# Stack transfers cut into plain 8- and 24-row copies, expert weights loaded expert by expert later in the kernel

## The diff under test

`stack_q` issues PARTS = 3 transfers of 24 rows, each a plain copy of the same 24 source rows, where it issued one of 72 rows with a broadcast. `stack_k` issues 9 transfers of 8 rows where it issued three of 24 rows with a broadcast. The bytes and the destinations are the same; the waits of PE count 9 and 3 increments of 16 instead of 3 and 1. `load_experts` becomes `load_expert(e)`: three transfers of 128 KB (gate, up and down of one expert; the ninth is the shared expert), issued behind the row maxima of steps 5 to 13 instead of all behind step 0. In all there are 27 weight transfers instead of 20, each from one contiguous matrix. Empty lines at the top of the file are dropped, so line numbers shift.

```diff
+EXPERT_LOADS_AT = 5
...
                 rows = parts_dram[0, b].rearrange("a (o d h) t -> o (a d) h t", o=1, d=HD)[:, :, heads, :]
-                sp.dma_start(q_stack[0:STACK, b % 2, heads, :].rearrange("p h t -> p (h t)"),
-                             rows.rearrange("o p h t -> o p (h t)").to_broadcast(
-                                 [PARTS, PARTS * HD, (heads.stop - heads.start) * BLK])).then_inc(stacked, 16)
+                for r in range(PARTS):
+                    sp.dma_start(q_stack[r * PARTS * HD:(r + 1) * PARTS * HD, b % 2, heads, :].rearrange("p h t -> p (h t)"),
+                                 rows.rearrange("o p h t -> (o p) (h t)")).then_inc(stacked, 16)
...
                 for r in range(PARTS):
-                    rows = parts_dram[1, b, r].rearrange("(o d h) t -> o d h t", o=1, d=HD)[:, :, heads, :]
-                    sp.dma_start(k_stack[r * PARTS * HD:(r + 1) * PARTS * HD, b, heads, :].rearrange("p h t -> p (h t)"),
-                                 rows.rearrange("o d h t -> o d (h t)").to_broadcast(
-                                     [PARTS, HD, (heads.stop - heads.start) * BLK])).then_inc(stacked, 16)
-
-            def load_experts():
-
-                for half, (w, s) in enumerate(((w_gate, s_gate), (w_up, s_up))):
-                    columns = slice(half * FF, (half + 1) * FF)
-                    sp.dma_start(w_gu[:, 0:E, columns], w.rearrange("e d f -> d e f")).then_inc(moe_loaded, 16)
-                    sp.dma_start(w_gu[:, E, columns], s).then_inc(moe_loaded, 16)
-                for e in range(E):
-                    sp.dma_start(wd[:, e, :, :], w_down[e].rearrange("(c p) d -> p c d", p=P)).then_inc(moe_loaded, 16)
-                sp.dma_start(wd[:, E, :, :], s_down.rearrange("(c p) d -> p c d", p=P)).then_inc(moe_loaded, 16)
+                    rows = parts_dram[1, b, r].rearrange("(d h) t -> d h t", d=HD)[:, heads, :].rearrange("d h t -> d (h t)")
+                    for a in range(PARTS):
+                        at = (r * PARTS + a) * HD
+                        sp.dma_start(k_stack[at:at + HD, b, heads, :].rearrange("p h t -> p (h t)"), rows).then_inc(stacked, 16)
+
+            def load_expert(e):
+
+                for half, (w, shared) in enumerate(((w_gate, s_gate), (w_up, s_up))):
+                    sp.dma_start(w_gu[:, e, half * FF:(half + 1) * FF], w[e] if e < E else shared).then_inc(moe_loaded, 16)
+                sp.dma_start(wd[:, e, :, :], (w_down[e] if e < E else s_down).rearrange("(c p) d -> p c d", p=P)
+                             ).then_inc(moe_loaded, 16)
...
                     if s == 0:
                         stack_q(1, slice(0, H), q_stacked[1])
                         stack_k(1, slice(0, H), k_stacked[1])
-                        load_experts()
+                    if EXPERT_LOADS_AT <= s < EXPERT_LOADS_AT + NE:
+                        load_expert(s - EXPERT_LOADS_AT)
...
-                        pe.wait_ge(k_stacked[c], STACKED * PARTS)
-                        pe.wait_ge(q_stacked[B], STACKED + (CLEARED if B >= 2 else 0))
+                        pe.wait_ge(k_stacked[c], STACKED * PARTS * PARTS)
+                        pe.wait_ge(q_stacked[B], STACKED * PARTS + (CLEARED if B >= 2 else 0))
...
-                        pe.wait_ge(moe_loaded, 16 * (4 + NE))
+                        pe.wait_ge(moe_loaded, 16 * 3 * NE)
```

More of the change, by code:

```diff
@@ L1242, in _ @@
                     if B == 0 and g == 0 and t == 0:
-                        pe.wait_ge(first_k_stacked, STACKED * PARTS)
-                        pe.wait_ge(first_q_stacked, STACKED)
+                        pe.wait_ge(first_k_stacked, STACKED * PARTS * PARTS)
+                        pe.wait_ge(first_q_stacked, STACKED * PARTS)
                     elif g == (1 if B == 0 else 0) and t == 0:
-                        pe.wait_ge(k_stacked[c], STACKED * PARTS)
-                        pe.wait_ge(q_stacked[B], STACKED + (CLEARED if B >= 2 else 0))
+                        pe.wait_ge(k_stacked[c], STACKED * PARTS * PARTS)
+                        pe.wait_ge(q_stacked[B], STACKED * PARTS + (CLEARED if B >= 2 else 0))
                     for i in range(2):
```

## The computation

```python
q, k, v = (proj(W, b) for W, b in ((Wq, bq), (Wk, bk), (Wv, bv)))      # 16 heads x 8
p  = softmax(where(causal, -inf, q @ k.T / sqrt(8)))
x1 = layernorm(x + (p @ v) @ Wo.T + bo)
logits = x1 @ router_w.T
xs  = x1 * sigmoid(max(logits))                                        # the token's best expert
moe = (silu(xs @ gate[e]) * (xs @ up[e])) @ down[e]                    # e = argmax(logits)
out = layernorm(x1 + moe + (silu(x1 @ s_gate) * (x1 @ s_up)) @ s_down)
```

## Baseline

| | us |
|---|---|
| time, median of 3 runs | 677.12 (675.03 to 679.25) |
| span of the profiled execution, first to last instruction | 662.1 |
| PE busy | 559.1 (84%) |
| DVE busy | 468.2 (71%) |
| ACT busy | 356.9 (54%) |
| POOL busy | 151.3 (23%) |

### One profiled run, no edit

The page is one execution under the profiler, slowest core; times in us unless marked ns, Lnnn a source line. Parts: engine busy times, 40 slices in busy tenths (PEclk is TensorE's granted clock), DMA queues, the critical chain, the costliest instruction groups (busy, mean ns, idle before and its releaser), DMA issues.

```text
span 662.1 us, 10390 instructions
## 1 busy us (share of the span) xinstructions
PE 559.1 (84%) x3497; PEld 237.3 (36%) x3497; DVE 468.2 (71%) x765; ACT 356.9 (54%) x803; POOL 151.3 (23%) x267
## 2 busy tenths in 40 slices
PE   6244812999976999999999999999999899999890
PEld 3122401343422333344333333333333323665360
DVE  6933810789974898888888888788885333676674
ACT  2000301566551777767777777776778797332250
POOL 9600210221211022020101010110101325425453
PEclk9755765899995999999999999999999999999996
DMA  3221453000210000211000000000000101222133
GB/s 87 76 116 51 123 126 108 2 2 1 94 81 21 2 2 1 70 82 47 1 2 0 2 2 1 2 1 1 2 1 2 35 25 29 59 41 60 33 65 91
DMA packets 22204, 25.61 MB, mean 39 GB/s; under 512 B 2282, under 2 KB 20658, under 8 KB 21570
## 3 DMA queue, kind: packets, MB, share of 16 engines
q1 hardware_dynamic: 20192, 21.67, 10.2%
q0 software_dynamic: 1536, 3.15, 2.5%
q10 hardware_dynamic: 424, 0.13, 0.1%
HBM read 17.44 MB, written 7.21 MB: 37 GB/s over the span
## 4 chain that ended last, share of the span: by engine, by line
PE 67%; DVE 9%; SPq 7%; DMA 6%; issue 4%; POOL 3%; ACT 1%; POOLq 0%; DVEq 0%; ACTq 0%
PE out_ps L1291 20%; PE ring_ps L1274 17%; PE score_ps L1250 17%; SPq L619 5%; DMA k_stack<-parts_dram 4%; DVE part_max L986 3%; PE score_ps L1380 2%; PE score_ps L1253 2%; PE ring_ps L1397 1%; PE ring_ps L1300 1%; DVE qk_parts L965 1%; POOL k_stack L809 1%; DVE qk_parts L967 1%; PE score_ps L1332 1%; SPq L610 1%
## 5 line engine op out<-in xcount | busy, mean ns | idle before, releaser
L986 DVE TENSOR_REDUCE part_max<-score_ps 128x2 f32<-128x1024 f32 (+3 forms) x320 | 327.7, 1062 | 115.3 <-PE score_ps L1253 82.7
L863 ACT ACTIVATE probs<-ring_ps 128x512 f32<-128x512 f32 (+3 forms) x611 | 285.1, 537 | 157.0 <-PE ring_ps L1274 154.8
L1250 PE MATMUL score_ps<-k_stack,q_stack 96*128 96x512 bf16 (+3 forms) x640 | 183.7, 366 | 41.3 <-DMA k_stack<-parts_dram 29.2
L1274 PE MATMUL ring_ps<-q_stack,k_stack 96*128 96x512 bf16 (+3 forms) x611 | 173.5, 354 | 28.1 <-DMA q_stack<-max_rows 26.4
L1291 PE MATMUL out_ps<-probs,v_aug 128*32 128x512 f32 (+3 forms) x1280 | 153.5, 552 | 3.7 <-POOL probs L730 3.2
L1250 PEld LDWEIGHTS score_ps<-k_stack,q_stack 96*128 96x128 bf16 x640 | 60.9, 102 | 131.7 <-issue 58.8
L1274 PEld LDWEIGHTS ring_ps<-q_stack,k_stack 96*128 96x128 bf16 x611 | 52.6, 99 | 141.9 <-ACT probs L863 69.8
L730 POOL TENSOR_SCALAR_AFFINE_SELECT probs<-probs 128x512 f32<-128x512 f32 x64 | 40.6, 634 | 189.5 <-ACT probs L863 189.2
L1253 PE MATMUL score_ps<-mask_qk,ident_bf 128*128 128x128 bf16 x256 | 56.8, 241 | 0.0
L1291 PEld LDWEIGHTS out_ps<-probs,v_aug 128*32 128x32 f32 x1280 | 25.5, 109 | 49.7 <-issue 24.2
L741 POOL CAST max_parts<-row_max 128x16 bf16<-128x16 f32 x48 | 9.4, 196 | 146.1 <-DVE row_max L994 144.1
(11 more groups left out here) (179 smaller groups left out, 427.4 us busy)
## 6 DMA issues: line engine op xcount, KB each, us to landing
q_stack<-parts_dram SPq DMA_DIRECT2D x3, 1152.0 KB
k_stack<-parts_dram SPq DMA_DIRECT2D x9, 384.0 KB
parts_dram<-qk_parts SPq DMA_DIRECT2D x8, 384.0 KB, 2.5
sorted_dram<-q_stack SPq DMA_DIRECT2D x30, 64.0 KB, 1.5
x_sb<-in_L_attn_x_dram SPq DMA_DIRECT2D x4, 256.0 KB, 5.1
w_gu<-n_L_ffn_expert_gate_dram SPq DMA_DIRECT2D x1, 1024.0 KB, 26.6
w_gu<-in_L_ffn_expert_up_dram SPq DMA_DIRECT2D x1, 1024.0 KB, 11.7
wd<-n_L_ffn_expert_down_dram SPq DMA_DIRECT2D x8, 128.0 KB, 3.3
```

Of the source, the lines that this page charges most:

```text
L863: act.activation(probs[:, n % RING, 0:w], bank(it)[:, 0:w], ACT.Exp, scale=SCALE).then_inc(probs_ready, 1)
L986: dve.tensor_reduce(out=part_max[:, s % 2, t, 2 * hp:2 * hp + 2, c], in_=score_ps[:, m % 2, :, 0:w], axis=AX.X, op=ALU.max).then_inc(score ...
L1250: last = mm(score_ps[:, m % 2, i, 0:w], q_stack[0:KROWS, B % 2, h, t * P:(t + 1) * P], k_stack[0:KROWS, c, h, 0:w], start=True, stop=c < B)
L1274: mm(bank(it)[:, 0:w], k_stack[0:KROWS, j // TPB, h, j % TPB * P:(j % TPB + 1) * P], q_stack[0:KROWS, B % 2, h, skip:BLK], start=True, sto ...
```

## On the chip

Run time went down by 6.9%.

The changed kernel takes 630.9 us (median of 4 runs, 628.2 to 632.1) against 677.4 us before (675.0 to 679.3): a ratio of 0.9315, 95% interval 0.9281 to 0.9349. The forecast was 617 with a range of 609 to 632, so the gain is 46.5 us where 60 were expected. The time lies in the range, but not in the 611 to 621 that the prediction gave its main case.

A forecast was written before the change was run, and what follows sets the result against it. Bound by four PE holes, from stacks limited to three engines and SP held up in weight loads before row maxima; 16.9 + 27.0 + 8.9 + 7 = 60 us gained, giving 617 us, range 609 to 632.

The forecast's parts named there:

- main case: Whole kernel: the holes go and PE's clock rises behind them; 611 to 621 us, chance 0.62.
- Rivals 2 and 3: Stack transfers: still over three engines, 658 us, chance 0.06; or a block over one engine, about 760 us, chance 0.03.
- its own sign: Profile after: the prediction is wrong if issues cost over 0.8 us or PE waits for the stacks again.
- rival 1: Early attention steps: the stalls go but PE's clock stays at half; 621 to 632 us, chance 0.25.
- first and second hole: PE's waits for block 0's k stack, before steps 0 and 1: step 1 starts at 41.2 us, 16.9 us gained.
- third hole: PE's wait for step 1's row maxima: maxima and stacks come about 8 us early, 27.0 us gained.
- fourth hole: PE's wait at the first scores on block 2, for its k stack: goes whole, 8.9 us gained.
- clock behind the holes: PE's half clock after the holes rises once idle time before goes: 7 us counted, bounds 0 and 12.
- Second hole: Rest of block 0's stacks, before step 1: by data at 214 GB/s over eight engines, landed by 39.4 us.
- first hole: PE's wait for step 0's first scores: k data there at 34.3 us against 35.9, bounds 32.9 and 36.0.
- Cost nothing: Weight loads behind the row maxima of steps 5 to 13: SP's idle time covers their issues, no time added.
- The rule against splitting: Skill's advice to coalesce small transfers: paid in turn, the stack before step 1 would land some 15 us later.

The follow-up runs named there:

- the control: The kernel before, unchanged, run and profiled again: 679.4 us, ratio 1.0012, profiled span 676.5 us.
- the two parts run alone: Two runs against the kernel before: only the weight loads moved, 663.6 us; only the stack transfers split, 648.7 us.
- whole-stacks run: Changed kernel with each part written to DRAM three times and each stack one plain transfer of 72 rows: 619.8 us.
- step 4: Changed kernel with q's rows on every third partition, k's on every fourth (ninth transfer neighbouring); values not the reference's: 622.2 us.
- step 8: Changed kernel with q's rows on every third partition, k's on every eighth (ninth transfer neighbouring); values not the reference's: 625.8 us.
- steps 4 and 1: Changed kernel with q's rows on every third partition, k's on every fourth (622.2 us) or on neighbouring ones (629.3 us); values not the reference's.
- step 3: Changed kernel with each stack transfer, of q and k alike, writing every third partition, products the same: 625.4 us.

## Afterwards

### Why the prediction was right and where it was wrong

**Right: what bounded the kernel, and what the change does to it.** Three engines under the broadcast, and SP held up before the row maxima: the two parts run alone each take their share out of the holes, the stacks go out 12 to a block, and the weights behind steps 5 to 13 cost SP 0.42 to 0.49 us an issue in time in which it would wait anyway. Rivals 2 and 3 did not happen. By its own sign the prediction was wrong all the same: PE waited for the stacks again, for a reason that no rival names. That 630.9 still lies in the range is luck in part: it lies in the stretch above 621, which was kept for rival 1 and so for another cause; the sum's own low ends gave 629. Issue costs, the widest unknown, were at the cheap end (0.33 for k, 0.37 to 0.48 for q's first ones).

**The terms.** The same instruction of PE in the control and in the changed kernel tells what was won up to there. The control's rows, beside those of the changed kernel's timeline above:

```profile
58.10 0.27 PE L1250 MATMUL score_ps<-k_stack,q_stack 96*128 96x128 bf16 x1 [15.01 <-DMA k_stack<-parts_dram]
...
112.58 1.01 PE L1274 MATMUL ring_ps<-q_stack,k_stack 96*128 96x512 bf16 x2 [25.29 <-DMA q_stack<-max_rows]
...
202.24 0.26 PE L1250 MATMUL score_ps<-k_stack,q_stack 96*128 96x128 bf16 x1 [9.28 <-issue]
```

58.10 - 49.20 = 8.9; 112.58 - 78.38 = 34.2; 202.24 - 158.85 = 43.4; 504.94 - 458.80 = 46.1 at the last scores of attention; and 676.5 - 629.3 = 47.2 at the end of the span.

| term | predicted | measured | how |
|---|---|---|---|
| first and second hole | 16.9 | 8.9 | step 1 at 49.2, not 41.2 |
| third hole | 27.0 | 25.3 | 34.2 - 8.9 |
| fourth hole | 8.9 | 7.6 | of the 9.2 between 34.2 and 43.4; 1.7 us of a wait for DVE remain |
| clock behind the holes | 7 | 4.3 | what is left: 1.6 of those 9.2, and 2.7 behind 43.4, up to 46.1; not measured by itself |
| expert stage | 0 | 1.1 | 47.2 - 46.1 |
| sum | 60 | 47.2 | |

**The step that failed** is in "Second hole": "2.36 MB at 214 GB/s". Eight engines were right; that each keeps the 26.7 GB/s that three had was not. Eight neighbouring partitions are two groups, and k's rows came at 79 GB/s. The stacks were there at 49.2 instead of 39.4. Of the 12.8 us too few, 8.0 are this one term, and they would be 10 if the first hole had not gone 2.0 us better than the sum had it. The bounds were at fault as well: they moved the price of an issue between its ends and left the rate of an engine at one value, which the trace of before shows for three engines only, writing three groups.

**The same error in "Third hole"** had no price in the changed kernel and would have had one nearby: block 1's data were through at 76, which is S + 27 with S = 49.2, not S + 19.2. So the "about 8 us early" were 2, as the run with the weights at step 0 showed. "Cost nothing" holds for the weights where the change puts them, not as a rule.

**The clock** was over-priced, in the way of rival 1: the granted clock is 0.50 to 0.51 up to 70 us, where the prediction had 1.00 from about 55, and PE had stood still again at 39 to 49 us. The time came out inside rival 1's interval, but at most some 3 us of the miss (7 - 4.3) are its mechanism. In the whole-stacks run, with no hole at step 1, the clock is 0.78 from 58 to 62 us and 1.00 behind. But the stop is not all that sets it: from 62 to 66 us it is 0.50 at step 4, with a stop of 3.8 us, and 0.64 at step 8, with 6.6. What does is open.

**The first hole** went better than its cheapest bound: scores at 32.3 (32.9 to 36.0 expected), since the issues cost 0.33 us and the last landed within 2 us.

**The rule against splitting** did not decide by its own reason: many transfers of 32 to 128 KB did overlap, issued in 3 us. But fewer and larger ones were the best of all in the end (whole stacks), with 13 engines at work where the small ones had about eight.

**The median and the span.** That 15 us lie around the span was wrong (1.7), yet it cancels in the sum, which is the median less 60. It does say that a single profiled execution can be 14 us off its kernel's usual time in a stage that the change doesn't touch.

### What to carry to other kernels

Count for a DMA not only the engines that its outermost dimension lets in, but also which destination partitions these engines write at the same time: eight engines on eight neighbouring partitions did no better than three engines on partitions eight apart. In this kernel one plain transfer over all rows of a stack beat nine small ones, even at the price of writing its source three times. And a transfer that moves out of one queue's way should be given the slack measured in the profile after, not the one worked out before: here 8 us were 2.

### What the runs showed of the hardware that was not expected

The rate of one DMA engine went from 21.2 GB/s down to 8.6 by the destination partitions of k's rows alone, with the same source, sizes and count of transfers (steps 4 and 1 in the table above); single 16 KB packets went from 611 to about 1880 ns.

Issuing a transfer whose destination steps over partitions costs about twice as much: nine k issues took 5.78 us at step 3 and 5.67 at step 4, against 2.97 for neighbouring partitions. Step 8 took 5.19.

In the expert stage engines stood for 1 to 5 us with nothing shown that held them. In the changed kernel's chain of work:

```profile
589.09 2.77 another core or an unknown queue
591.91 4.87 another core or an unknown queue
```

The program runs on one core, and the profiled execution of before had none of these. What they are stays open.
